# One fp32 product of tanh for the newest scores, and VectorE's low part moved behind the scans

### What is the reference?

```python
def step(carry, ht):
    H_prev, H_prev_tilde = carry          # windows of 5 items, (B, 5, D)
    temp = jnp.tanh(H_prev @ W1 + (ht @ W2)[:, None, :] + H_prev_tilde @ W3)
    w_t = jax.nn.softmax(temp @ v, axis=1)
    ht_hat = jnp.sum(H_prev_tilde * w_t, axis=1)
    ht_tilde = ht + jax.nn.relu(ht_hat)
    H_prev = jnp.concatenate([H_prev[:, 1:, :], ht[:, None, :]], axis=1)
    H_prev_tilde = jnp.concatenate([H_prev_tilde[:, 1:, :], ht_tilde[:, None, :]], axis=1)
    return ((H_prev, H_prev_tilde), ht_tilde)
...
t = t + _L1_attn_ref(_ln_t(t), v, W1, W2, W3)
t = t + _L1_ffn_ref(_ln_t(t), Wr, br, F1, b1, F2, b2)   # 8 experts, top 2, gelu
```

### Which lines change?

The scores of the newest item come from one fp32 product of `Tf` with a weight `vrep_ws` (v times 64, fp32), in place of three fp16 products of `Tp` with `vp`. ScalarE writes `Tf` ahead of `Tp[0]`. The low part `Tp[1]` is now read only by the `nvw` products of the next step; VectorE forms it behind the scans of its step, and it forms the halves `DE` first in the step. The `nvw` products move from between the two pairs of `w3w` products to behind the `w2w` products, with waits for `t1_ready` and `t2_ready`. Part of VectorE's work for the experts' router moves from ahead of the scans to behind them, and two of its steps come one step earlier. In steps that have no experts' unit there are three products without a reader instead of one, and they wait for `Tp[0]`.

```diff
             def tanh_of_item(p):
+                act.activation(Tf[p][:, :], psA[p][:, 0:W5], ACT.Tanh, scale=1 / WS).then_inc(tf_ready, 1)
                 act.activation(Tp[0][p][:, :], psA[p][:, 0:W5], ACT.Tanh, scale=1 / WS).then_inc(t1_ready, 1)
-                act.activation(Tf[p][:, :], psA[p][:, 0:W5], ACT.Tanh, scale=1 / WS).then_inc(tf_ready, 1)
...
-            PRODUCTS = [(0, 0), (1, 0), (0, 1)]
+            PRODUCTS = [(0, 0), (0, 1), (1, 0)]
             ALL_PRODUCTS = PRODUCTS + [(1, 1)]
+            FIRST_PART, SECOND_PART = [(0, 0), (1, 0)], [(0, 1), (1, 1)]
...
                         relu = [bc(C16[p][:, :, 1]), bc(R2[p][:, :])]
                         pe.wait_ge(r1_ready, n)
-                        product(in5(psA[p][:, 0:W5]), w3w, relu, False, False, ALL_PRODUCTS[:2])
-
-                        if k == 0 and i == 1:
-
-                            pe.wait_ge(t2_ready, 1)
-                        product(psS[p][:, 0:W4], nvw, [Tp[j][1 - p][:, B:W5] for j in range(2)], True, False)
-
+                        product(in5(psA[p][:, 0:W5]), w3w, relu, False, False, FIRST_PART)
                         pe.wait_ge(r2_ready, n)
-                        product(in5(psA[p][:, 0:W5]), w3w, relu, False, True, ALL_PRODUCTS[2:]).then_inc(projected, 1)
+                        product(in5(psA[p][:, 0:W5]), w3w, relu, False, True, SECOND_PART).then_inc(projected, 1)
                     if chain:
 
                         if first:
 
+                            pe.wait_ge(t1_ready, 1)
                             pe.wait_ge(tf_ready, 1)
                         product(psA[q][:, 0:W5], w2w, h_parts(k, i + 1, WIN), True, False)
                     if chain and not first:
 
+                        pe.wait_ge(t1_ready, n)
+                        pe.wait_ge(t2_ready, n)
+                        product(psS[p][:, 0:W4], nvw, [Tp[j][1 - p][:, B:W5] for j in range(2)], True, False)
                         pe.wait_ge(g_ready, n)
                         pe.wait_ge(f_ready, n)
                         pe.matmul(psS[p][:, 0:W4], fold_w, GF[1 - p][:, :], start=False, stop=False)
 
-                        tanh4 = [Tp[j][p][:, 0:W4] for j in range(2)]
-                        pe.wait_ge(t1_ready, n + 1)
-                        product(psS[p][:, 0:W4], vw, tanh4, False, False, PRODUCTS[:2])
+                        pe.wait_ge(tf_ready, n + 1)
+                        pe.matmul(psS[p][:, 0:W4], vrep_ws[:, :], Tf[p][:, 0:W4], start=False, stop=True).then_inc(score_ready, 1)
                     if chain:
                         product(in5(psA[q][:, 0:W5]), w13w, [bc(h) for h in h_parts(k, i, 1)],
                                 False, False)
+
                     if chain and not first:
-                        pe.wait_ge(t2_ready, n + 1)
-                        product(psS[p][:, 0:W4], vw, tanh4, False, True, PRODUCTS[2:]).then_inc(score_ready, 1)
-
-                    if chain and not first:
-                        pe.matmul(psA[p][:, 64:64 + WARM], w2w[0], warm_in, start=True, stop=True)
+                        pe.wait_ge(t1_ready, n + 1)
+                        for _ in range(1 if unit else IDLE_ALONE):
+                            pe.matmul(psA[p][:, 64:64 + WARM], w2w[0], warm_in, start=True, stop=True)
...
-                    if chain and not (k == 0 and i == 0):
-
-                        dve.wait_ge(tf_ready, n + 1)
-                        dve.tensor_tensor(Tp[1][p][:, :], Tf[p][:, :], Tp[0][p][:, :], ALU.subtract
-                                          ).then_inc(t2_ready, 1)
-
-                        if not (k == 0 and i == 1):
-                            dve.wait_ge(c_ready, n - 1)
-                            dve.wait_ge(yh_ready, n - 1)
-                            halves(p, q, 0, -0.5).then_inc(d_ready, 1)
-                            halves(p, q, 1, 0.5).then_inc(e_ready, 1)
+                    here = chain and not (k == 0 and i == 0)
+                    if here and not (k == 0 and i == 1):
+                        dve.wait_ge(c_ready, n - 1)
+                        dve.wait_ge(yh_ready, n - 1)
+                        halves(p, q, 0, -0.5).then_inc(d_ready, 1)
+                        halves(p, q, 1, 0.5).then_inc(e_ready, 1)
                     if early:
-                        early_work(i, *early)
-                    if not (chain and not (k == 0 and i == 0)):
-                        if expert:
-                            add_expert(*expert)
-                    else:
-
-                        dve.wait_ge(th_ready, n)
+                        early_in_front(i, *early)
+                    if here:
+
                         dve.wait_ge(d_ready, n)
                         dve.wait_ge(e_ready, n)
+                        dve.wait_ge(th_ready, n)
                         mix(p, 0, B, C16[q]).then_inc(r1_ready, 1)
                         mix(p, 0, B).then_inc(crit_ready, 1)
 
@@ -1012,10 +1010,16 @@
                                                  ).then_inc(y_ready, 1)
 
                         mix(p, B, W5).then_inc(c_ready, 1)
+                        dve.wait_ge(t1_ready, n + 1)
+                        dve.wait_ge(tf_ready, n + 1)
+                        dve.tensor_tensor(Tp[1][p][:, :], Tf[p][:, :], Tp[0][p][:, :], ALU.subtract
+                                          ).then_inc(t2_ready, 1)
                         dve.wait_ge(y_ready, n + 1)
                         dve.tensor_scalar(yh[:, :], y, 0.5, None, ALU.mult).then_inc(yh_ready, 1)
-                        if expert:
-                            add_expert(*expert)
+                    if early:
+                        early_behind(i, *early)
+                    if expert:
+                        add_expert(*expert)
```

More of the change, by code:

```diff
@@ L60 @@
 WARM = 384
+IDLE_ALONE = 3
 NODES = 64
@@ L116, in build @@
         vrep = sb("vrep", [P, P])
+        vrep_ws = sb("vrep_ws", [P, P])
         def parts(name, n):
@@ L234, in build @@
         projected = sem("projected")
+        vws = sem("vws")
         t1_ready = sem("t1_ready")
@@ L512, in tile @@
                         act.copy(acc[par][:, :], psT[:, 0:P]).then_inc(copied, TS)
-                    if early and i == 4:
+                    if early and i == 3:
                         act.wait_ge(xn_ps, jb + TS)
@@ L642, in _ @@
             pe.wait_ge(split, SPLITS)
-            PRODUCTS = [(0, 0), (1, 0), (0, 1)]
+            pe.wait_ge(vws, 1)
+            PRODUCTS = [(0, 0), (0, 1), (1, 0)]
             ALL_PRODUCTS = PRODUCTS + [(1, 1)]
+            FIRST_PART, SECOND_PART = [(0, 0), (1, 0)], [(0, 1), (1, 1)]
             def product(out, weight, data, start, stop, which=PRODUCTS):
@@ L653, in product @@
                 return mm
-            w2w, w3w, w13w, vw, nvw = ([t[:, :] for t in w] for w in (w2p, w3p, w13p, vp, nvp))
+            w2w, w3w, w13w, nvw = ([t[:, :] for t in w] for w in (w2p, w3p, w13p, nvp))
             def h_parts(k, i, steps):
@@ L668, in early_work @@
                     pe.transpose(psT[:, 0:P], t2T[:, :, :].rearrange("p b t -> p (b t)"), ident).then_inc(tok_ps, TS)
-                if i == 3:
+                if i == 2:
                     pe.wait_ge(xn_done, jb + TS)
@@ L779, in _ @@
             dve.wait_ge(ld_w, 16 * 4)
+            dve.tensor_scalar(vrep_ws[:, :], vcol[:, 0:1].to_broadcast([P, P]), WS, None, ALU.mult).then_inc(vws, 1)
             dve.tensor_copy(vrep[:, :], vcol[:, 0:1].to_broadcast([P, P])).then_inc(prep, 1)
@@ L899, in _ @@
             dve.tensor_copy(GF[1][NODES:P, :], g_init[NODES:P, :]).then_inc(g_ready, 1)
+            dve.wait_ge(t1_ready, 1)
             dve.wait_ge(tf_ready, 1)
-            dve.wait_ge(t1_ready, 1)
             dve.tensor_tensor(Tp[1][1][:, :], Tf[1][:, :], Tp[0][1][:, :], ALU.subtract).then_inc(t2_ready, 1)
@@ L908, in _, with early_in_front, early_behind @@
                                   ALU.mult).then_inc(ready, 1)
-            def early_work(i, par, jb):
+            def early_in_front(i, par, jb):
                 n = jb + TS
-                if i == 1:
+                if i == 7:
+                    dve.wait_ge(top_done, n)
+                    dve.tensor_scalar(dl[:, :], lg[:, :], top[:, 0:1], None, ALU.subtract).then_inc(dl_done, TS)
+                if i == 9:
+                    dve.wait_ge(rl_done, n)
+                    dve.reciprocal(r2[:, :], rl[:, :]).then_inc(r2_done, TS)
+                if i == 10:
+                    dve.wait_ge(el_done, n)
+                    dve.reduce_sum(es[:, :], el[:, :], AX_X).then_inc(es_done, TS)
+            def early_behind(i, par, jb):
+                n = jb + TS
+                if i == 0:
                     dve.wait_ge(tok_ps, n)
                     dve.bn_stats(mst[:, :], psT[:, 0:P]).then_inc(stats, TS)
-                if i == 2:
                     dve.wait_ge(stats, n)
                     dve.bn_aggr(mmv[:, :], mst[:, :]).then_inc(aggr, TS)
-                if i == 5:
+                if i == 4:
```

(2 more changed lines are left out.)

### What does the profiler show before the change?

The page is one execution under the profiler, slowest core; times in us unless marked ns, Lnnn a source line. Parts: engine busy times, 40 slices in busy tenths (PEclk is TensorE's granted clock), DMA queues, the critical chain, the costliest instruction groups (busy, mean ns, idle before and its releaser), DMA issues. The chain is left out here.

```text
span 594.1 us, 20752 instructions
## 1 busy us (share of the span) xinstructions
PE 550.2 (93%) x6720; PEld 426.9 (72%) x6720; DVE 424.0 (71%) x2758; ACT 408.6 (69%) x1935; POOL 94.6 (16%) x234
## 2 busy tenths in 40 slices
PE   6999745899999999999999999999999999999986
PEld 4555314668877787878787878787878787878775
DVE  2456576666777777777777777777777777777753
ACT  3235634666777777777777777777777777777764
POOL 1000043011111111111111111111111111111111
PEclk9555555555989999999999999999999999999999
DMA  8000000000000000000000000000000000000000
GB/s 234 5 2 1 0 0 2 2 2 2 3 7 3 8 2 8 2 7 3 7 2 8 3 7 3 8 1 8 3 6 3 8 2 7 3 6 3 6 3 10
DMA packets 7514, 5.92 MB, mean 10 GB/s; under 512 B 1216, under 2 KB 6896, under 8 KB 7408
## 3 DMA queue, kind: packets, MB, share of 16 engines
q1 hardware_dynamic: 6784, 4.57, 2.7%
q10 hardware_dynamic: 528, 0.03, 0.1%
q0 software_dynamic: 96, 0.00, 0.0%
HBM read 3.55 MB, written 1.05 MB: 8 GB/s over the span
## 5 line engine op out<-in xcount | busy, mean ns | idle before, releaser
L953 DVE TENSOR_TENSOR_SCAN CC<-th,DE 128x16 f32<-128x16 f32 x510 | 115.5, 226 | 0.9 <-issue 0.6
L755 PE MATMUL bank<-f,hid 128*128 128x128 f32 x512 | 114.6, 306 | 0.9 <-ACT hid L471 0.6
L651 PE MATMUL bank<-Tp,vp 128*128 128x32 f16 x765 | 102.7, 187 | 8.4
L524 ACT ACTIVATE GF<-Z,cst 64x32 f32<-64x32 f32 x255 | 105.3, 413 | 7.5 <-ACT Z L505 0.4
L717 PE MATMUL bank<-GF,cst 128*128 128x32 f32 x510 | 103.2, 286 | 0.6 <-ACT GF L524 0.4
L651 PE MATMUL bank<-xnT,f1p 128*128 128x128 f16 x1024 | 100.1, 221 | 0.6 <-ACT hid L471 0.6
L500 ACT ACTIVATE th<-bank 128x32 f32<-128x32 f32 x255 | 51.0, 200 | 71.7 <-PE bank L651 71.7
L471 ACT ACTIVATE hid<-bank,b1T 128x128 f32<-128x128 f32 x256 | 94.8, 371 | 6.5 <-PE bank L651 5.7
L651 PEld LDWEIGHTS bank<-xnT,f1p 128*128 128x128 f16 x1024 | 78.7, 97 | 17.0 <-issue 1.0
L717 PEld LDWEIGHTS bank<-GF,cst 128*128 128x128 f32 x510 | 81.6, 201 | 12.6 <-issue 0.8
L730 PE MATMUL bank<-hp,w2p 128*128 128x384 f16 x255 | 86.8, 340 | 0.0
(11 more groups left out here) (144 smaller groups left out, 930.3 us busy)
## 6 DMA issues: line engine op xcount, KB each, us to landing
x_tok<-in_x_dram SPq DMA_DIRECT2D x4, 256.0 KB, 4.6
f<-in_L_ffn_W_dram SPq DMA_DIRECT2D x1, 1024.0 KB
out_dram<-acc SPq DMA_DIRECT2D x16, 64.0 KB
w<-in_L_attn_W_dram SPq DMA_DIRECT2D x3, 64.0 KB, 4.0
cst<-shape_constants_dram SPq DMA_DIRECT2D x1, 148.5 KB, 2.4
wfg<-in_L_conv_Wf_dram ACTq DMA_DIRECT2D x1, 8.0 KB, 2.2
wfg<-in_L_conv_Wg_dram ACTq DMA_DIRECT2D x1, 8.0 KB, 2.2
bhc<-in_L_conv_bh_dram POOLq DMA_DIRECT2D x1, 0.1 KB, 3.6
```

Source lines behind the costliest of these rows:

```text
L524: act.activation(GF[p][0:NODES, :], Z[p][:, :], ACT.Tanh, bias=half_nodes, scale=half_nodes).then_inc(f_ready, 1)
L651: mm = pe.matmul(out, weight[i], data[j], start=(start and n == 0), stop=(stop and n == len(which) - 1))
L755: mm = pe.matmul(psO[e % 2][:, 0:D], hid[u % 2][:, :], f2[:, u, :], start=(half == 0), stop=(half == HH - 1))
L953: return dve.tensor_tensor_scan(flat[0], flat[1], flat[2], 0.0, ALU.mult, ALU.add)
```

### What were the times without the change?

| what | value |
|---|---|
| time, median of 3 runs | 587.74 us (585.41 to 593.89) |
| profiled execution: its own time, its span | 595.85 us, 594.1 us |
| busy TensorE products / weight loads | 550.2 us / 426.9 us |
| busy VectorE / ScalarE / GpSimd | 424.0 / 408.6 / 94.6 us |
| granted TensorE clock, 60 to 145 us | 0.50 |
| granted TensorE clock, 145 to 150, then 150 to 170 us | 0.74, then 1.00 |
| granted TensorE clock, 170 to 180, then to the end | 0.83, then 1.00 |
| TensorE busy, 300 to 400 us | 97.57 of 100 us, 1378 products |

### What did the forecast say?

The prediction took the recurrence as the bound: 255 dependent steps of about 1.84 us. Each would grow by 0.06 to 0.08 us, 15 to 20 us in all, with the clock nearly even: 604 us, range 582 to 618.

### What happened to the run time?

The changed kernel takes 705.82 us (median, 690.79 to 722.39) against 589.05 us. The ratio is 1.17 with an interval of 1.163 to 1.184: clearly slower, and far more than forecast.

The account below looks back on a forecast made before the run.

Parts of the forecast that it names:

- the trap: On TensorE, nvw products wait for the low part behind the long scan; fold starts at 0.56 instead of 0.35 us.
- 0.06 after its input: On TensorE before the change, the last score product started 0.06 us after VectorE's subtraction ended, at 0.90 from the long scan.
- The next long scan comes 0.75 later: On VectorE before the change, the next long scan came 0.75 us after the last score product ended at 1.09.
- The other links: Chain after the long scan: subtraction from 0.20, taking 0.20; nvw about 0.1; fold at most 0.22; fp32 product 0.38 us.
- nearly even: Idle products touch 22 steps at 0.50 clock, where the fp32 chain costs more; a rise before 147 us gives some back.
- the rival of the prediction: Low part arrives before the fold could start; 0.14 us less per step, about 552 us; faster by over 2% had 0.17.

### Why was the prediction wrong?

The change computes the newest scores with one fp32 product of tanh, and lets VectorE form the fp16 low part only behind its scans. The prediction saw the trap in this: products that the next step needs early (those with `nvw`) wait for that low part, ahead of the fold and the fp32 product on the same in-order engine. It said 604 us, so the direction was right. The kernel took 705.8 us against 589.1, a ratio of 1.17.

**The main cause is the order in which waits are named, at two places on this chain.** An instruction carries its first-named wait; the others stand in a separate wait instruction ahead of it, as the traces show. The change names `th_ready` last at the scan (the weights from ScalarE) and `t2_ready` last at the `nvw` products (the low part from VectorE), and these are the two semaphores that come last in time. With both named first, and nothing else altered, the kernel took 609.8 instead of 705.8 us and a full-clock step 1.88 instead of 2.09 us. That is 96 of the 117 us lost, and by the ratios (1.033 instead of 1.174) the same share. The shorter steps are 54 of the 96 us (0.21 us 255 times); in the profiled executions, which are 98 us apart, another 36 go with a higher granted clock in the loop and 12 lie ahead of the loop. The scan's order alone gave 646.2 us.

The Trainium skill, page "Perfetto Trace Analysis", section "Per-engine timelines", draws VectorE's instructions as waiting in a hardware queue, while an instruction of the sequencer alone waits on the sequencer and delays the fetch of the next one. If the separate wait, in the trace a semaphore instruction of its own, is of that second kind, the trace agrees in direction; the 0.10 us at the scan is from the runs, not from the page.

**The step of the prediction that failed: the latencies around the moved work were taken over from the rows of before.** "0.06 after its input" for the `nvw` products was measured before on a product that carries its only wait; here it was 0.15, and the products started 0.52 us after the long scan instead of 0.46. "The next long scan comes 0.75 later" after the last score product held the old wait order of the scan; here it was 0.84. So the step was 2.09 us, where the prediction had 1.90 to 1.92. Both orders can be read in the diff. The other links were right to 0.03 us: the low part 0.20 behind the long scan and 0.17 long, 0.13 from the `nvw` products to the fold, the fold's 0.21 until the fp32 product, and 0.39 for that product. With the two waits put right, its end came 1.14 us after the long scan, where the prediction said 1.15 to 1.17, and the next long scan 0.74 later.

**The clock was the second mis-sized term.** It was called nearly even. In the profiled executions the clock did rise earlier, at 138 us instead of 148; but the first 16 steps, all at half clock, cost 10 us more than before, and later the clock fell back to its 0.50 level (1.2 GHz) in stretches, which left some 24 us of the loop's 93.5. What TensorE did before such a fall: from 340 to 397 us, at 1.00, its products were busy for 50.3 of 57 us (55.5 before the change), with a gap of about 0.17 us ahead of the `nvw` products in each step. One product without a reader in that gap, 384 columns, brought the granted clock between 200 and 400 us from 0.92 to 1.00 and the profiled loop from 569.0 to 549.9 us, with the full-clock step unchanged at 2.09. That kernel took 665.1 us, a ratio of 1.123 instead of 1.174, which is some 30 us. The Trainium skill, page "TensorE: Matmul & The Clock Gate", part 1 on the HAM clock gate, says that the throttled state is the default and activity releases it; this run agrees in that more products kept the clock at 1.00.

**The position of the low part is what put the second wait on the path.** With only the low part moved back in front of the scans, the kernel took 588.3 us, equal to before within its interval, and a step 1.82 us: the `nvw` products then find the low part ready, though their waits are named as in the change. So the rival of the prediction, a fp32 product bound by tanh alone at about 552 us, was a real case, only not the one that the code had. With the low part in front and the scan's old wait order the kernel took 560.3 us, by the ratio 4% less than before (0.946 to 0.969), and a step 1.73 us. What is then left of the change, the fp32 product and the other moves together, is a gain; no run tried the fp32 product by itself.

Left open: the run with the scan's order alone gained more than its shorter steps explain (about 49 us by the ratios, against 25). The granted clock is the likely rest, but no run separated it. Part of what differs between two profiled executions lies in the prologue, which these runs leave as it is: the loop began anywhere from 84.7 to 97.0 us. Nor was the wait order swapped in the kernel before.

### What carries over to other kernels?

Where an instruction has several waits, name first the one whose semaphore comes last; on this chain of dependent steps a separate wait that ended last cost about 0.1 us per step and place, and it is visible in a diff that seems only to reorder lines. Before a value is formed "later, off the path", look for its first reader in the next step and for what stands behind that reader on the same engine. A short gap in TensorE that recurs in every step went here with a lower clock, so look at the granted clock by stretch before a sum of steps is trusted.

### What did the runs show of the hardware?

- A separate wait that held the last semaphore cost 0.10 us in each step at VectorE's scan (0.33 against 0.23 us from the start of `th`), with the low part behind the scans and in front of them alike. At the `nvw` products on TensorE the start came 0.15 against 0.06 us after their input.
- Two fp32 products of 128x32 in a row whose inputs are ready start 0.21 us apart at full clock (403.20 and 403.41), and 0.42 us apart in the stretches at 0.50.
- The granted clock fell to 0.50 in stretches although TensorE's products were busy in 90 of 100 us and, between 200 and 400 us, had no gap over 0.72 us; with 384 more columns in each step it stayed at 1.00 from 200 to 400 us.
